# Attention by tiles of 128 queries for four heads, where it was by blocks of 512 queries of one head

### What does this kernel compute?

```python
q = _rope((h @ Wq.T).reshape(b, sl, 16, 128), cos, sin)
k = _rope((h @ Wk.T).reshape(b, sl, 4, 128), cos, sin)
v = (h @ Wv.T).reshape(b, sl, 4, 128)
k, v = (jnp.repeat(z, 4, axis=2) for z in (k, v))
scores = where(causal, q @ k.T * 128 ** -0.5, -inf)
attn = softmax(scores) @ v
out = ((g_slc + g_swa) * attn) @ Wo.T
x = x + out
...
```

### What does the change do?

A unit becomes one tile of 128 queries for all four heads of the key head. Slot n is now head n % 4 of tile n // 4. `pT` holds the four heads side by side for each key tile, so that a value product has always 512 columns, and a unit's products come in one run, ahead of the turning in every fourth slot. Output products come per tile (eight events of 256 columns instead of four of 512). The q blocks of all heads are kept (`q` has 2 x 4 blocks), events and weight cuts have other slots, and the first pass starts with four roped q blocks instead of two.

```diff
 
-    EVENTS = {1: ("q", 2, 0), 3: ("v", 0, 0), 5: ("q", 3, 0), 7: ("o", 2, -1), 9: ("k", 1, 0), 11: ("q", 4, 0),
-              13: ("v", 1, 0), 15: ("q", 5, 0), 17: ("o", 3, -1), 19: ("q", 6, 0), 21: ("q", 7, 0),
-              23: ("o", 0, 0), 25: ("k", 0, 1), 27: ("q", 0, 1), 29: ("q", 1, 1), 30: ("o", 1, 0)}
+    EVENTS = {0: ("k", 1, 0), 1: ("o", 6, -1), 2: ("q", 4, 0), 4: ("v", 0, 0), 5: ("o", 7, -1), 6: ("q", 5, 0),
+              8: ("q", 6, 0), 10: ("v", 1, 0), 11: ("o", 0, 0), 12: ("q", 7, 0), 14: ("o", 1, 0), 17: ("o", 2, 0),
+              18: ("k", 0, 1), 20: ("q", 0, 1), 21: ("o", 3, 0), 22: ("q", 1, 1), 24: ("q", 2, 1), 25: ("o", 4, 0),
+              26: ("q", 3, 1), 29: ("o", 5, 0)}
     ROPES = [e[0:2] for e in EVENTS.values() if e[0] in "qk"]
-    START = [("k", 0), ("q", 0), ("q", 1)]
+    START = [("k", 0), ("q", 0), ("q", 1), ("q", 2), ("q", 3)]
     START_LAG = 1
 ...
         if what in "qk":
-            at = slot + 2 if what == "k" else max(slot + 2, TB * (which + UNITS * ahead) - TB - 1)
-            CUTS[at] = (what, which, ahead)
-    WK_AT, WQ_AT, WO_AT = 10, 22, 18
+            CUTS[slot + 2] = (what, which, ahead)
+    WK_AT, WQ_AT, WO_AT = 9, 14, 6
     with ExitStack() as ctx:
 ...
         v = Split(pool, "v", [P, QT, DH])
-        q = Split(pool, "q", [P, 2, BLK])
+        q = Split(pool, "q", [P, 2, HG, BLK])
         straight, swapped = pool.sb("rope_straight", [P, BLK]), pool.sb("rope_swapped", [P, BLK])
 ...
         pT = Split(pool, "probT", [P, QT, BLK])
-        oT = Split(pool, "headsT", [P, 2, HG, BLK])
+        oT = Split(pool, "headsT", [P, 2, HG * P])
 
 ...
 
-            u = n // TB
-            return u, u % HG, u // HG, u // HG * TB + n % TB
+            i = n // HG
+            return i, n % HG, i // TB, i
 
 ...
                     pl.wait_ge(s_rh, m)
-                    dst = q[:, which % 2, :] if what == "q" else (k0[:, b, :], k1[:, :])[which]
+                    dst = q[:, which // HG, which % HG, :] if what == "q" else (k0[:, b, :], k1[:, :])[which]
                     take_rest(pl, dst[1], roped[:, :], dst[0]).then_inc(s_rl, 1)
 ...
             def _(pe):
-                prime(pe, (s_pj, NR - len(START)), (s_vp, 2), (s_sc, SLOTS), (s_tr, NP), (s_pv, 2 * UNITS), (s_op, 4))
+                prime(pe, (s_pj, NR - len(START)), (s_vp, 2), (s_sc, SLOTS), (s_tr, NP), (s_pv, UNITS), (s_op, UNITS))
 
 ...
                     elif what == "o":
-                        pe.wait_ge(s_xa, (g + ahead) * 4 + which + 1)
+                        pe.wait_ge(s_xa, (g + ahead) * UNITS + which + 1)
                     else:
 ...
 
-                def outputs(g, quarter, hk):
-                    c = quarter // 2
+                def outputs(g, u, hk):
                     pe.wait_ge(s_wl["wo"], hk + 1)
-                    pe.wait_ge(s_ol, g * UNITS + HG * (c + 1))
-                    for t in range(2):
-                        cols = slice((quarter % 2 * 2 + t) * P, (quarter % 2 * 2 + t + 1) * P)
-                        for h in range(HG):
-                            ins = matmul_split(pe, bank[:, t * D:(t + 1) * D], oT[:, c, h, cols], wo[:, h, :],
-                                               h == 0, h == HG - 1)
+                    pe.wait_ge(s_ol, g * UNITS + u + 1)
+                    for h in range(HG):
+                        ins = matmul_split(pe, bank[:, 0:D], oT[:, u % 2, h * P:(h + 1) * P], wo[:, h, :],
+                                           h == 0, h == HG - 1)
                     ins.then_inc(s_op, 1)
 ...
                     u, h, c, i = tile(n)
-                    if n % TB == 0:
-                        pe.wait_ge(s_rl, rope_count(g, "q", u))
+                    if i % TB == 0:
+                        pe.wait_ge(s_rl, rope_count(g, "q", c * HG + h))
                     if n == HG * TB:
 ...
                     dst = score[n % 2]
-                    lhs = q[:, u % 2, i % TB * P:(i % TB + 1) * P]
+                    lhs = q[:, c, h, i % TB * P:(i % TB + 1) * P]
                     for kb in range(c + 1):
 ...
 
-                def pv(g, u, half):
-                    c = u // HG
-                    pe.wait_ge(s_pl, through(g, TB * u + 2 * half + 1))
-                    if u % HG == 0 and half == 0:
+                def pv(g, u):
+                    c, last_head = u // TB, HG * u + HG - 1
+                    if u % TB == 0:
                         pe.wait_ge(s_vl, g * 2 + c + 1)
                     pe.wait_ge(s_ol, g * UNITS + u)
-                    first, end = 2 * half * P, 2 * (half + 1) * P
-                    last_key = TB * c + 2 * half + 1
-                    for j in range(last_key + 1):
-                        lo = max(first, (j - TB * c) * P)
-                        ins = matmul_split(pe, pv_bank[:, lo:end], v[:, j, :], pT[:, j, lo:end], j == 0, j == last_key)
+                    for part, lo, width in parts(last_head):
+                        pe.wait_ge(s_pl, g * NP + part + 1)
+                        for j in range(lo, lo + width):
+                            ins = matmul_split(pe, pv_bank[:, :], v[:, j, :], pT[:, j, :], j == 0, j == u)
                     ins.then_inc(s_pv, 1)
 ...
                 logits.pe_turn(pe)
+                for i in range(NBLK - 1, len(START)):
+                    start_project(i)
                 norm.wait(pe)
 ...
                             pe.wait_ge(s_gs, 1)
+                        if s % HG == HG - 1:
+                            if s >= 2 * HG - 1:
+                                pv(g, s // HG - 1)
+                            elif not first:
+                                pv(g - 1, UNITS - 1)
                         if s >= LAG:
 ...
                             turn_tile(g - 1, s - LAG + SLOTS)
-                        if s % 2:
-                            if s > TB:
-                                pv(g, s // TB - 1, s % TB // 2)
-                            elif not first:
-                                pv(g - 1, UNITS - 1, s % TB // 2)
 
 ...
                         turn_tile(g, n)
-                    pv(g, UNITS - 1, 0)
-                    pv(g, UNITS - 1, 1)
-                    outputs(g, 2, hk)
-                    pe.wait_ge(s_xa, g * 4 + 3)
-                    outputs(g, 3, hk)
+                    pe.wait_ge(s_xa, g * UNITS + UNITS - 2)
+                    outputs(g, UNITS - 2, hk)
+                    pv(g, UNITS - 1)
+                    pe.wait_ge(s_xa, g * UNITS + UNITS - 1)
+                    outputs(g, UNITS - 1, hk)
 
 ...
                     if what == "q":
-                        act.wait_ge(s_sc, g * SLOTS + TB * (which - 1))
-                        dst = q.hi[:, which % 2, :]
+                        c = which // HG
+                        act.wait_ge(s_sc, g * SLOTS if c else (g - 1) * SLOTS + HG * TB)
+                        dst = q.hi[:, c, which % HG, :]
                     elif which == 0:
 ...
                     act.wait_ge(s_vp, g * 2 + c + 1)
-                    act.wait_ge(s_pv, g * 2 * UNITS)
+                    act.wait_ge(s_pv, g * UNITS)
                     act.copy(v.hi[:, c * TB:(c + 1) * TB, :].rearrange("p t d -> p (t d)"), bank[:, :]).then_inc(s_vh, 1)
 ...
                     u, h, c, i = tile(n)
-                    act.wait_ge(s_pv, (g * UNITS + u) * 2 - 1 + n % TB // 2)
+                    act.wait_ge(s_pv, g * UNITS + u)
                     for part, lo, width in parts(n):
                         act.wait_ge(s_tr, g * NP + part + 1)
-                        act.copy(pT.hi[:, lo:lo + width, i % TB * P:(i % TB + 1) * P],
+                        act.copy(pT.hi[:, lo:lo + width, h * P:(h + 1) * P],
                                  turn[part % 2][:, 0:width * P].rearrange("p (j q) -> p j q", j=width)).then_inc(s_ph, 1)
 ...
                 def head_hi(g, u):
-                    c, h = u // HG, u % HG
-                    act.wait_ge(s_pv, (g * UNITS + u + 1) * 2)
-                    act.wait_ge(s_op, g * 4 - 2 + 2 * c)
-                    act.copy(oT.hi[:, c, h, :], pv_bank[:, :]).then_inc(s_oh, 1)
+                    act.wait_ge(s_pv, g * UNITS + u + 1)
+                    act.wait_ge(s_op, g * UNITS + u - 1)
+                    act.copy(oT.hi[:, u % 2, :], pv_bank[:, :]).then_inc(s_oh, 1)
 
 ...
                 norm.act(act, logits, start_block)
-                start_block(len(START))
                 act.wait_ge(logits.s_t, 1)
                 act.activation(both[:, :, :], psum[4].rearrange("p (t g) -> p t g", t=NT), ACT.Sigmoid).then_inc(s_gs, 1)
+                for i in range(NBLK - 1, len(START) + 1):
+                    start_block(i)
 
 ...
                             straight_copy(rope_count(g + e[2], e[0], e[1]))
+                        if s % HG == HG - 1:
+                            exps(g, s)
+                            if s >= 2 * HG - 1:
+                                head_hi(g, s // HG - 1)
+                            elif not first:
```

(42 more changed lines are left out.)

### What does the profiler show before the change?

How to read it: one execution, slowest core, us unless ns; L and a number is a source line. 1 busy time by engine, 2 the same in 40 slices (tenths; PEclk the granted TensorE clock), 3 DMA queues, 4 the chain that set the end, 5 groups by cost and what they waited for, 6 DMA issues and landing times. The chain is left out here.

```text
span 2545.3 us, 35653 instructions
## 1 busy us (share of the span) xinstructions
PE 2287.9 (90%) x11940; PEld 1672.3 (66%) x11940; DVE 1706.2 (67%) x3357; ACT 1169.8 (46%) x2271; POOL 1194.9 (47%) x1031
## 2 busy tenths in 40 slices
PE   5999968999999999999969999799798889977798
PEld 3767756888888888888847677579432333323587
DVE  4344246677777767677653442487898989899776
ACT  4333125565555555555543331242466465745331
POOL 4221126565666656566332212152167676777241
PEclk9999979999999999999979999899799989989899
DMA  3000010000000000000020000000100000000101
GB/s 104 1 1 1 1 59 1 1 14 1 10 4 12 10 1 2 1 1 1 1 71 1 1 1 1 27 26 1 28 1 1 1 0 1 1 0 1 29 24 34
DMA packets 26121, 30.04 MB, mean 12 GB/s; under 512 B 5697, under 2 KB 23361, under 8 KB 25938
## 3 DMA queue, kind: packets, MB, share of 16 engines
q1 hardware_dynamic: 25938, 27.73, 3.4%
HBM read 25.63 MB, written 2.10 MB: 11 GB/s over the span
## 5 line engine op out<-in xcount | busy, mean ns | idle before, releaser
L1973 POOL TENSOR_TENSOR mamba_state_times_C<-mamba_state,mamba_C_on_all 128x512 f32<-128x512 f32 x256 | 340.4, 1350 | 162.1 <-DVE mamba_state L2437 121.3
L1406 POOL TENSOR_SCALAR attn_prob<-attn_prob,attn_inv_row_sum,attn_step_gate 128x256 f32<-128x256 f32 (+7 forms) x256 | 210.7, 824 | 252.1 <-DVE attn_inv_row_sum L1721 249.9
L103 POOL TENSOR_TENSOR gffn_hiddenT_lo<-gffn_gate_up,gffn_hiddenT_hi 128x512 fp32r<-128x512 f32 x88 | 113.4, 1289 | 444.7 <-ACT gffn_hiddenT_hi L688 444.7
L2046 PE MATMUL banks<-mamba_state_times_C,all_ident 128*128 128x512 f32 x512 | 273.9, 636 | 7.1 <-POOL mamba_state_times_C L1973 5.7
L1632 ACT CAST attn_probT_hi<-banks 128x512 fp32r<-128x512 f32 (+3 forms) x384 | 172.2, 484 | 233.8 <-PE banks L1520 233.8
L103 DVE TENSOR_TENSOR attn_probT_lo<-banks,attn_probT_hi 128x512 fp32r<-128x512 f32 (+3 forms) x384 | 200.1, 549 | 54.9 <-ACT attn_probT_hi L1632 53.1
L1714 DVE TENSOR_REDUCE attn_row_max<-banks 128x1 f32<-128x256 f32 (+7 forms) x256 | 192.2, 751 | 65.8 <-PE banks L1511 65.2
L1624 ACT ACTIVATE attn_prob<-banks,attn_minus_max 128x256 f32<-128x256 f32 (+7 forms) x256 | 192.5, 752 | 39.5 <-DVE attn_minus_max L1716 39.5
L746 DVE TENSOR_TENSOR gffn_gate_up<-gffn_silu_gate,banks 128x512 f32<-128x512 f32 x88 | 60.5, 688 | 217.5 <-PE banks L642 190.5
L2265 ACT ACTIVATE banks<-mamba_delta,mamba_A 128x512 f32<-128x512 f32 x244 | 168.2, 691 | 66.7 <-DVE mamba_state L2437 64.9
L107 PE MATMUL banks<-attn_probT_hi,attn_v_hi 128*128 128x256 f32 (+1 forms) x640 | 184.4, 288 | 15.5 <-DVE attn_probT_lo L103 15.5
(11 more groups left out here) (405 smaller groups left out, 6656.8 us busy)
## 6 DMA issues: line engine op xcount, KB each, us to landing
rffn_w<-in_f_w SPq DMA_DIRECT2D x16, 256.0 KB, 2.8
gffn_raw_w<-in_f_gate_proj_w SPq DMA_DIRECT2D x2, 1408.0 KB, 6.5
gffn_raw_w<-in_f_up_proj_w SPq DMA_DIRECT2D x2, 1408.0 KB, 9.4
gffn_raw_w<-in_f_down_proj_w SPq DMA_DIRECT2D x2, 1408.0 KB, 6.5
all_x<-in_x SPq DMA_DIRECT2D x1, 2048.0 KB, 8.4
attn_wq<-in_at_wq SPq DMA_DIRECT2D x4, 512.0 KB, 4.2
attn_wo<-in_at_wo SPq DMA_DIRECT2D x4, 512.0 KB, 3.9
rffn_w<-in_f_w SPq DMA_DIRECT2D x16, 128.0 KB, 2.7
```

Source lines behind the costliest of these rows:

```text
L103: return eng.tensor_tensor(lo, value, hi.bitcast(F32), ALU.subtract)
L1406: pl.tensor_scalar(pr, pr, rden[:, n:n + 1], step_gate[:, b, i, h:h + 1], ALU.mult, ALU.mult).then_inc(s_sp, 1)
L1973: pl.tensor_tensor(hc[:, g % HCR, :], h[:, g % HR, :], call[:, g // C % 2, :], ALU.mult).then_inc(s_hc, 1)
L2046: pe.matmul(bankY[c][:, :], consts["ident"][:, :], hc[:, g % HCR, :], start=False, stop=True, skip_group_check=True).then_inc(s_y, 1)
```

### What were the times without the change?

| | us |
|---|---|
| median of 3 runs | 2553.18 (2552.31 to 2553.97) |
| the profiled execution, its own time | 2547.08 |
| its span | 2545.3 |
| PE busy, whole span | 2287.9 (90%) |
| DVE / ACT / POOL busy, whole span | 1706.2 / 1169.8 / 1194.9 |

### What happened to the run time?

The edit cost 3.3% of the run time.

The changed kernel takes 2636.92 us (median of 4 runs, 2628.37 to 2639.52), the kernel before 2553.57 us beside it. The ratio is 1.033, with a 95% interval of 1.0308 to 1.0352: 83 us more, where 15 less were forecast.

The account below looks back on a forecast made before the run. The prediction took TensorE's issue time to bound the attention stage: 19 to 25 us less from wider value products, 7 us more from idle time (4) and two extra q blocks (3), giving 2538 us, range 2520 to 2558.

Parts of the forecast that it names:

- TensorE bounds the stage, so the sum is its issue time: Attention stage: TensorE is busy 107.39 of 112 us at full granted clock, so its issue time gives the sum.
- Idle time grows by half a us per pass, since the events mostly lie in slots without value products: TensorE in the attention passes: idle time grows about half a us per pass, 4 us in all; other engines have slack.
- the waits I named: Attention passes: value-product runs up to 5.6 us ahead of turning, and an output event right behind v on the same bank.
- Wide value products save 19 to 25 us: Value products, per pass: 240 matmuls become 108, 27.5 us becomes 25.1, plus fewer operand switches; 19 to 25 us over eight passes.
- The strongest way to the other side is that the runs of value products hold back the cutting of tiles: 64 value-product runs: TensorE waits 0.7 us more each for cut tiles, 45 us in all, 2576 us; chance of slower 0.14.
- Two more q blocks at the start cost 3 us: Before the first pass, where TensorE is not full: roping two more q blocks, estimated at 3 us.

### Why was the prediction wrong?

The main cause of the 83 us is the order of the events: the change makes output products per tile, so 20 events instead of 16 share the 32 slots of a pass and one bank, next to one another, and each waits until VectorE or ScalarE has emptied the bank for it. With the new unit kept, but output products for two tiles in one event and the 16 events in even slots, the kernel took 2586.6 us beside 2548.4 before, 38 more instead of 83: 45 of the 83 us were gone. The remaining 38 stay with the new unit under the best table of events tried, and no run tells the unit's share from that of the table.

- **"TensorE bounds the stage, so the sum is its issue time": this step failed.** TensorE was at 96% of the stretch before, and from that I read that the others had slack on average. But each engine works its slots in a fixed order with one bank for events and two for turned tiles, so what counts is VectorE's work in each single slot, and not its 82 us of 112. TensorE's idle time over the eight passes (from the first mask product to the last) went from 44.1 us of 872.0 to 106.5 of 961.8, 62 more.

- **"Idle time grows by half a us per pass, since the events mostly lie in slots without value products": missed by more than a factor of ten; this is the term that was mis-sized, 4 us in all where 62 came.** Of the waits I named, that of an output event right behind v is real: 25.3 us over the stage where ScalarE's cut of v made TensorE wait 7.1 before. The one I did not see is larger: a projection right behind an output event waits for the residual, which stands on VectorE behind the swap of the projection before it, 35.3 us in 21 waits of up to 2.2 us. With nothing changed but the residual ahead of the swap, the kernel took 2607.1 us instead of 2636.9, and these waits were gone. Moving events was enough in the old layout too: six of them moved by one slot each made the kernel before take 2614.3 us instead of 2552.5, though part of that was one block of q that came too late for its scores.

- **The clock was left out.** I took the spacings at the full granted clock, since it was 1.00. Behind some gaps of 1.7 to 2.2 us it went to the lower of its two levels, 1.2 GHz: it was 0.54 in the two microseconds behind a gap of 2.03 us at 836 us. Behind others it did not: from 963.2 us on, right behind a gap as long, it was 1.00. The mean over the passes was 0.94, where it was 0.99. A mean of 0.94 says about 12% of the time at half clock, so about 6% of 855 busy microseconds lost, some 50 us, against 5 to 8 by the 0.99 of the kernel before: I estimate some 45 us more. With the output products of two tiles in one event and the events in even slots the mean over the 672 us is 1.00 again, so this part of the loss belongs to the events as well. By the Trainium skill, page "TensorE: Matmul & The Clock Gate", section "Part 1: The HAM clock gate (the "warmup" mystery)", the array runs at 1.2 GHz when it has not been busy and at 2.4 GHz when it has; the trace agrees, with 0.42 us from start to start behind the gap for 512 columns that take 0.2325 us in a busy stretch.

- **"Wide value products save 19 to 25 us": the mechanism was right, and a run shows part of the size.** Their spacing is 0.226 us for 512 columns, even a little less than the 0.2325 I used, and so 108 of them take 24.4 us a pass where the 240 took 27.5, 25 us in eight passes. Splitting each into two of 256 columns in the kernel with events in even slots cost 7 us (2593.5 against 2586.6 us), where these spacings give 12; the rest, from the products of 128 columns that fell away and the switches between runs, is counted and not measured by itself. With 62 more idle and about 45 at the low clock, less 25 saved, the sum is 82 of the 90 us by which the eight passes grew.

- **"The strongest way to the other side is that the runs of value products hold back the cutting of tiles": half right, as the smaller part.** I gave it 45 us (the 2576 us named for it leave out the 7 us counted for idle time and the start). With the events in even slots 38 us of loss are left, although the value products should save their 20. TensorE idles 79.2 us of the eight passes there, 35 more than before, and it waits for low parts ahead of value products 41 times in 672 us, 23.5 us in all, against 12 times and 9.3 us before. A unit's products need the tile turned one slot before, and the next unit's tiles can't be cut before they end: with the turning ahead of them the changed kernel took 2647.0 us instead of 2636.9, no gain, as the waits moved behind the run. How the 38 us divide between this, the eight narrow slots in a row whose scores wait for the exponentials, and slow swaps is left open; so is what it costs that ScalarE now makes its exponentials ahead of the cutting in every fourth slot, which no run undid.

- **"Two more q blocks at the start cost 3 us": neither shown nor refuted.** The first mask product came at 391.8 instead of 387.1 us, but in three other kernels with the same start it came at 388.1, 388.6 and 394.3 us.

### What carries over to other kernels?

When each engine runs a fixed order of slots, judge a new order by the slowest engine's work in each slot, and follow each shared bank from its writer to the one that frees it, with all that stands ahead on that engine; busy shares of a pass do not show it. The slot table alone moved a kernel with the same work by 45 us (2586.6 against 2631.7 us), about twice what the wider matmuls were counted to give. A wait of 2 us can cost TensorE more than 2 us, as behind some of them the clock fell to its lower level.

### What did the hardware show that I had not expected?

VectorE's swap of a rope and GpSimd's operations hold one another up when they meet. In the kernels before and after, a half of the swap takes 0.69 us alone, up to 1.7 us beside GpSimd's work on a rope, and up to 2.8 us beside its cut of the output weights. Minimum, median and maximum in ns of its second half, first in the kernel before and then after the change:

```profile
L1703 DVE TENSOR_TENSOR attn_rope_swapped<-attn_rope_straight,attn_sin x80: 684/685/1678, 373.8 to 1226.9; 64x512 f32<-64x512 f32 x80
```

```profile
L1703 DVE TENSOR_TENSOR attn_rope_swapped<-attn_rope_straight,attn_sin x80: 684/1650/2830, 374.2 to 1299.3; 64x512 f32<-64x512 f32 x80
```

Two in ten halves were slow before, six in ten after, and the swaps took 189 us in place of 126. In the changed kernel six of the ten ropes of a pass stand two slots behind another, and the second halves of their swaps are slow in nearly every pass; but before, four did, and two of those swaps took 0.7 us a half, so the distance alone does not decide it. In the slot shown with the result, GpSimd first cuts the rope before (to 833.29 us) and then makes its product with the cosines (833.43 to 834.95 us), while VectorE swaps; the two halves of the swap end at 833.83 and 835.50 us, each about 0.54 us behind a GpSimd operation. The Trainium skill, page "SBUF — State Buffer", section "🔬 SBUF: two separate sides", says that a VectorE operation with two SBUF inputs and a GpSimd operation that reads SBUF take a shared pair of ports as an exclusive lock, and the later one fully blocks; these two ends agree with it. GpSimd's product with the cosines took 1.52 us there, where it takes 1.28 alone.
